# Feed-forward products of two batches as 2x2 blocks: seven block products instead of eight

### Which function is being tuned?

```python
q  = layernorm(q_x,  ln_q_g,  ln_q_b)  @ Wq.T            # (8, 512, 512)
kv = layernorm(kv_x, ln_kv_g, ln_kv_b) @ Wkv.T           # (8, 120, 1024)
attn = softmax(einsum('bhqd,bhkd->bhqk', q, k) * scale)
x = q_x + (attn @ v) @ Wo.T + bo
h = silu(x @ W1.T + b1)                                  # (8, 512, 2048)
x = x + h @ W2.T + b2
```

### What was edited?

Two batches are taken together (4 pairs). In the first product, the two halves of the hidden rows and the two halves of D make a 2x2 block matrix of weights, and the halves of D by the two batches make a 2x2 block matrix on the right; in the second, W2 and the hidden values are cut alike. Each 2x2 by 2x2 product is made of seven block products on sums and differences of the blocks (with a few additions of results) instead of eight. So for each pair there are 8 units u of the first product with 42 matmuls each, and then 56 units (7 products by 8 u) of the second with 6 each.

The seven left blocks of the weights are sums and differences of blocks of W1 and W2. They are prepared once: raw blocks are loaded, GpSimd forms four sums, ScalarE writes the high part and GpSimd or VectorE the low part of the seven blocks to one buffer (`stage`), and that is stored to a DRAM scratch tensor. For W1 this is done during the attention stage, one u per batch from batch 1 on and the last in the tail; for W2 during the first product of pair 0, one u beside each of its 8 units. From then on the weights are not resident: for every pair, each u of the first product and each two units of the second load theirs from DRAM scratch to a ring of eight slots. The right-hand sides (x and hidden values) get their sums on GpSimd (for pair 0 x on VectorE), and are split on ScalarE and VectorE. The hidden units that ran among the last attention slots are gone.

```diff
+PREP_ADD = {2: "S1", 3: "S3", 5: "S2", 6: "S4"}
+PREP_HI = {3: slice(0, 3), 8: slice(3, 7)}
+PREP_LO = {12: (0, 1), 13: (2, 3), 14: (4, 5), 15: (6,)}
...
+DOWN = [1, 5, 6, 2, 7, 3, 4]
+UNITS = len(DOWN) * QUADS
...
+T_RING = 4
+T_FROM = {1: 0, 5: 0, 6: 0, 2: 2, 7: 1, 3: 3, 4: 2}
...
+    w1_scr = nc.dram_tensor("w1_scratch", [QUADS, P, 7, 512], F32).ap()
+    w2_scr = nc.dram_tensor("w2_scratch", [7, P, QUADS, 512], F32).ap()
...
+        stage = placed(prepared, "stage", [P, 7, 512], F32R)
...
+        t_hi, t_lo = sl("t_hi", [P, T_RING, NQ], F32R), sl("t_lo", [P, T_RING, NQ], F32R)
+        y_buf = sl("y_buf", [P, 4, 2, NQ])
+        x_raw = sl("x_raw", [P, 2, 2, 2 * NQ])
+        x_left = sl("x_left", [P, 7, 2, 2 * NQ], F32R)
+        ring = sl("ring", [P, 8, 1024], F32R)
+        h = sl("h", [P, QUADS, 4, NQ])
+        w_copy, z1_copy, z2_copy = (sl(n, [P, NQ]) for n in ("w_copy", "z1_copy", "z2_copy"))
...
+            def store_prepared(n):
+                sp.wait_ge(prep_lo, 7 * (n + 1))
+                sp.dma_start(w1_scr[n], stage[:, :, :].bitcast(F32)).then_inc(prep_stored, 16)
...
+            def load_a(p, u):
+                slot, _ = loads["A", p, u]
+                sp.dma_start(ring[:, slot, :].bitcast(F32), w1_scr[u, :, 2:4, :].rearrange("p j n -> p (j n)")).then_inc(ring_loaded[slot], 16)
+            def load_b(p, u):
+                slot, _ = loads["B", p, u]
+                to = ring[:, slot:slot + 3, :].rearrange("p c n -> p (c n)").bitcast(F32)
+                sp.dma_start(to[:, 0:1024], w1_scr[u, :, 0:2, :].rearrange("p j n -> p (j n)")).then_inc(ring_loaded[slot], 16)
+                sp.dma_start(to[:, 1024:2560], w1_scr[u, :, 4:7, :].rearrange("p j n -> p (j n)")).then_inc(ring_loaded[slot], 16)
+            def load_c(p, c):
+                slot, _ = loads["C", p, c]
+                i, at = DOWN[c // 4], 2 * (c % 4)
+                sp.dma_start(ring[:, slot, :].bitcast(F32), w2_scr[LEFT[i], :, at:at + 2, :].rearrange("p u n -> p (u n)")).then_inc(ring_loaded[slot], 16)
...
+            for p in range(PAIRS):
+                if p == 0:
+                    store_prepared(QUADS - 1)
+                    load_raw(QUADS + 1)
+                for u in range(QUADS):
+                    if u + 2 < QUADS:
+                        sp.wait_ge(p2_mm, QUADS * p + u + 1)
+                        if p == 0:
+                            sp.wait_ge(prep_stored, 16 * (u + 3 + 1))
+                        load_a(p, u + 2)
+                    if p == 0:
+                        n = QUADS + u
+                        sp.wait_ge(prep_lo, 7 * QUADS + 2 * (u + 1))
+                        sp.dma_start(w2_scr[:, :, u, :].rearrange("j p n -> p j n"), stage[:, :, :].bitcast(F32)).then_inc(prep_stored, 16)
+                        if n + 2 < 2 * QUADS:
+                            load_raw(n + 2)
+                    if u + 2 < QUADS:
+                        sp.wait_ge(x_mm, 4 * (QUADS * p + u + 1))
+                        load_b(p, u + 2)
...
+                if p == 0:
+                    sp.wait_ge(prep_stored, 16 * (2 * QUADS + 1))
+                    for c in range(5):
+                        load_c(p, c)
...
+            def prepare(i, s):
+                if s in PREP_ADD:
+                    name = PREP_ADD[s]
+                    if name == "S1":
+                        pool.wait_ge(raw_loaded[0], 32 * i)
+                    if name == "S2":
+                        pool.wait_ge(prep_add, 4 * i - 3)
+                    if name == "S4":
+                        pool.wait_ge(prep_add, 4 * i - 1)
+                    add(0, name).then_inc(prep_add, 1)
+                for j in PREP_LO.get(s, ()):
+                    pool.wait_ge(prep_hi, 2 * i - (1 if j < 3 else 0))
+                    pool.tensor_tensor(stage[:, j, 256:512], comb[0][:, j + 1, :], stage[:, j, 0:256].bitcast(F32), ALU.subtract).then_inc(prep_lo, 1)
...
-                    if tail and s in TAIL_HIDDEN:
-                        for m, k in units(TAIL_HIDDEN, s, sum(LAST_HIDDEN.values())):
-                            if m == 2 and k == 0:
-                                pe.wait_ge(exp_done, B * SLOTS)
-                            hidden_unit(0, m, k)
...
-            def ffn(b):
-                first = is_at(b, 0)
-                for m in range(FT + 1):
-                    if m < FT and not (first and m < 3):
-                        for k in range(KT):
-                            hidden_unit(b, m, k)
-                    if m > 0:
-                        f = m - 1
-                        _, _, w2_hi, w2_lo = ffn_w[f]
-                        pe.wait_ge(h_ready, b * FT + f + 1)
-                        for o in range(KT):
-                            if f == 0 and not first:
-                                pe.wait_ge(y_done, (b - 1) * KT + o + 1)
-                            elif f == 0 and o >= 2:
-                                pe.wait_ge(x2_evac, B * KT - 3 + o)
-                            mm = product(acc2[o][:, :], w2_hi[:, o * P:(o + 1) * P], w2_lo[:, o * P:(o + 1) * P],
-                                         h_hi[:, f % 2, :], h_lo[:, f % 2, :], f == 0, f == FT - 1)
-                            if f == FT - 1:
-                                mm.then_inc(f2_mm, 1)
-                        if first and f == 0:
-                            mm.then_inc(h0_used, 1)
-            ffn(0)
-            with pe.Fori(1, B) as b:
-                ffn(b)
+            def left_times_right(p, u, i, out, start):
+                for kk in range(2):
+                    hi, lo = left1(p, u, i, 0, kk), left1(p, u, i, 1, kk)
+                    columns = slice(kk * NQ, (kk + 1) * NQ)
+                    mm = product(out[:, :], hi, lo, x_left[:, XT[i], 0, columns], x_left[:, XT[i], 1, columns],
+                                 start and kk == 0, kk == 1, not start)
+                return mm
+            def wait_ring(key):
+                slot, count = loads[key]
+                pe.wait_ge(ring_loaded[slot], count)
+            def p5(p, u):
+                wait_ring(("A", p, u))
+                if u >= 2:
+                    pe.wait_ge(z2_copied, QUADS * p + u - 1)
+                elif p > 0:
+                    pe.wait_ge(y_done, 4 * p - 1)
+                else:
+                    pe.wait_ge(exp_done, B * SLOTS)
+                if u == 0:
+                    pe.wait_ge(xr_ready, 7 * (p + 1))
+                left_times_right(p, u, 5, z_bank[u % 2], True).then_inc(p5_mm, 1)
+            def p2(p, u):
+                if u >= 2:
+                    pe.wait_ge(w_copied, QUADS * p + u - 1)
+                elif p > 0:
+                    pe.wait_ge(y_done, 4 * p - 3)
+                left_times_right(p, u, 2, w_bank[u % 2], True).then_inc(p2_mm, 1)
+            def up_unit(p, n):
+                i, u = DOWN[n // QUADS], n % QUADS
+                outs = z_bank if i in (5, 3) else w_bank if i == 2 else y_bank
+                if n % 2 == 0:
+                    wait_ring(("C", p, n // 2))
+                if u == 0:
...
+                pe.wait_ge(r_ready, UNITS * p + n + 1)
+                t = n % T_RING
+                for o in range(2):
+                    mm = product(outs[o][:, :], left2(p, n, 0, o), left2(p, n, 1, o), t_hi[:, t, :], t_lo[:, t, :],
+                                 u == 0 and i in (1, 5, 2), u == QUADS - 1, i in (6, 7, 3, 4))
+                mm.then_inc(t_used, 1)
+            for p in range(PAIRS):
+                p5(p, 0)
+                p2(p, 0)
+                for u in range(QUADS):
+                    x, q = x_bank[u % 2], QUADS * p + u
+                    if u >= 2:
+                        pe.wait_ge(h_done, 32 * p + 4 * (u - 1))
+                    elif p > 0:
+                        pe.wait_ge(h_done, 32 * p)
+                    elif u == 1:
+                        pe.wait_ge(o_ready, B * NG)
+                    wait_ring(("B", p, u))
+                    left_times_right(p, u, 1, x, True).then_inc(x_mm, 1)
+                    pe.wait_ge(z1_copied, q + 1)
+                    left_times_right(p, u, 3, z_bank[u % 2], False).then_inc(p3_mm, 1)
+                    pe.wait_ge(c_done, 3 * q + 1)
+                    left_times_right(p, u, 6, x, False).then_inc(x_mm, 1)
+                    if u + 1 < QUADS:
+                        p5(p, u + 1)
+                    elif p > 0:
+                        up_unit(p, 0)
+                    pe.wait_ge(c_done, 3 * q + 2)
+                    left_times_right(p, u, 7, x, False).then_inc(x_mm, 1)
+                    if u + 1 < QUADS:
+                        p2(p, u + 1)
+                    elif p > 0:
+                        up_unit(p, 1)
+                    pe.wait_ge(c_done, 3 * q + 3)
+                    left_times_right(p, u, 4, x, False).then_inc(x_mm, 1)
+                for n in range(0 if p == 0 else 2, UNITS):
+                    up_unit(p, n)
...
+            def prepare_high(i, s):
+                if s in PREP_HI:
```

(200 more changed lines are left out.)

361 lines of the change are left out of this document (248 added, 113 removed).

### What did one profiled run look like?

How to read it: one execution, slowest core, us unless ns; L and a number is a source line. 1 busy time by engine, 2 the same in 40 slices (tenths; PEclk the granted TensorE clock), 3 DMA queues, 4 the chain that set the end, 5 groups by cost and what they waited for, 6 DMA issues and landing times.

```text
span 1128.3 us, 16213 instructions
## 1 busy us (share of the span) xinstructions
PE 1106.7 (98%) x5516; PEld 897.7 (80%) x5516; DVE 540.4 (48%) x1016; ACT 411.4 (36%) x1405; POOL 199.8 (18%) x192
## 2 busy tenths in 40 slices
PE   6999999999999999999999999999999999999998
PEld 5777777787777777888888888888888888888887
DVE  6986877878878674444114214124114124114222
ACT  3258887877878882321111111111111111111110
POOL 6325445455455330000000000000000000000000
PEclk8999999999999999999999999999999999999999
DMA  7443232331431433233002002002002001101000
GB/s 219 156 138 107 76 120 93 97 120 58 123 129 47 155 113 112 94 131 113 1 1 112 0 0 112 0 0 106 5 0 77 34 0 74 37 0 46 28 0 37
DMA packets 49541, 80.98 MB, mean 72 GB/s; under 512 B 21035, under 2 KB 21035, under 8 KB 47467
## 3 DMA queue, kind: packets, MB, share of 16 engines
q1 hardware_dynamic: 49515, 80.65, 21.7%
HBM read 49.57 MB, written 22.68 MB: 64 GB/s over the span
## 4 chain that ended last, share of the span: by engine, by line
PE 88%; DVE 6%; ACT 3%; issue 1%; DMA 0%; POOL 0%; SPq 0%; DVEq 0%; ACTq 0%; POOLq 0%
PE bank L415 26%; PE bank L417 25%; PE bank L416 25%; PE bank L541 5%; PE bank L561 4%; PE bank L579 2%; ACT probs L755 2%; PE bank L426 2%; DVE x_tok L800 1%; DVE neg_max L905 1%; DVE q_pair L816 1%; ACT q_pair L706 1%; DVE q_pair L813 1%; DVE q_pair L821 0%; DMA probs_t<-in_ctx 0%
## 5 line engine op out<-in xcount | busy, mean ns | idle before, releaser
L725 ACT ACTIVATE h_f<-bank,vec 128x512 f32<-128x512 f32 x128 | 88.2, 690 | 581.7 <-PE bank L417 581.7
L883 DVE CAST h_hi<-h_f 128x512 fp32r<-128x512 f32 x128 | 54.6, 426 | 473.2 <-ACT h_f L725 471.2
L755 ACT ACTIVATE probs<-bank,neg_max 128x120 f32<-128x120 f32 x512 | 177.8, 363 | 63.8 <-DVE neg_max L905 61.6
L415 PE MATMUL bank<-x_hi,w_hi 128*128 128x512 f32 x512 | 199.7, 390 | 0.0
L416 PE MATMUL bank<-x_hi,w_lo 128*128 128x512 f32 x512 | 199.2, 389 | 0.0
L417 PE MATMUL bank<-x_lo,w_hi 128*128 128x512 f32 x512 | 199.2, 389 | 0.0
L415 PE MATMUL bank<-h_hi,w_hi 128*128 128x512 f32 x512 | 199.2, 389 | 0.0
L416 PE MATMUL bank<-h_hi,w_lo 128*128 128x512 f32 x512 | 199.2, 389 | 0.0
L417 PE MATMUL bank<-h_lo,w_hi 128*128 128x512 f32 x512 | 199.2, 389 | 0.0
L396 POOL TENSOR_TENSOR probs<-probs,row_inv 128x480 f32<-128x480 f32 x128 | 127.1, 993 | 201.5 <-DVE row_inv L890 201.3
L905 DVE TENSOR_REDUCE neg_max<-bank 128x4 f32<-128x480 f32 x128 | 83.6, 653 | 63.2 <-PE bank L541 61.4
(11 more groups left out here) (100 smaller groups left out, 1306.5 us busy)
## 6 DMA issues: line engine op xcount, KB each, us to landing
x_tok<-in_x SPq DMA_DIRECT2D x8, 1024.0 KB, 5.8
xT_now<-in_xT SPq DMA_DIRECT2D x8, 1024.0 KB, 4.8
x_scratch<-x_out SPq DMA_DIRECT2D x32, 256.0 KB, 2.1
x_in<-x_scratch SPq DMA_DIRECT2D x8, 1024.0 KB, 5.3
w_raw<-in_w SPq DMA_DIRECT2D x32, 256.0 KB, 2.9
x_res<-x_in SPq DMA_DIRECT2D x8, 1024.0 KB, 4.6
out_y<-w_raw SPq DMA_DIRECT2D x32, 256.0 KB, 2.1
k_pair<-k_scratch SPq DMA_DIRECT2D x128, 60.0 KB, 2.0
```

Source lines behind the costliest of these rows:

```text
L415: pe.matmul(out, hi, moving_hi, start=start, stop=False)
L725: act.activation(h_f[:, m % 2, :], hidden_bank(b, m)[:, :], ACT.Silu, bias=vec[:, V_B1 + m:V_B1 + m + 1]).then_inc(silu_done, 1)
L755: e = act.activation(probs[:, g % 2, t, h * NK:(h + 1) * NK], s_bank[s % 2][:, h * NK:(h + 1) * NK], ACT.Exp, bias=neg_max[:, g % 2, c:c + ...
L883: dve.tensor_copy(h_hi[:, m % 2, :], h_f[:, m % 2, :]).then_inc(hhi_done, 1)
```

### What were the times without the change?

| | |
|---|---|
| time, median of 3 runs | 1132.93 us (1130.96 to 1133.43) |
| span of the profiled execution | 1128.3 us |
| TensorE busy | 1106.7 us (98%) |
| VectorE / ScalarE / GpSimd busy | 540.4 / 411.4 / 199.8 us |
| chain of waits, share of TensorE | 88% |
| DMA | 80.98 MB, 72 GB/s over the span |

### Did it help?

The edit cost 7.5% of the run time.

The changed kernel takes 1216.79 us (1213.84 to 1218.8, four runs); the kernel before took 1132.12 us in the same comparison. The ratio is 1.0749 (95% interval 1.0736 to 1.0762): 7.5% slower, 85 us. The matmul count fell as meant (5516 to 5132 in the page), but TensorE's share of the span fell from 98% to 89% and VectorE, GpSimd and the DMA do far more.

What follows compares the result with a forecast made beforehand. TensorE was taken to bound the feed-forward stage. Fewer matmuls gave -87 us and the added costs +74, so -13 us and 1120 us, range 1095 to 1149.

Steps and rivals of the forecast that it cites:

- 384 matmuls go, -87 us: Feed-forward stage: matmuls fall from 3072 to 2688 at 0.227 us each, -87 us, expected kept for pairs 1 to 3.
- Preparing W1 in the attention stage: Attention stage, where TensorE is busy for 337.89 of 340 us: the added preparation of W1 costs +3 us.
- the attention's tail: End of the attention stage: it loses the hidden units that filled it, +4 us.
- First product of pair 0: Feed-forward, pair 0: preparing and storing W2 makes each of 8 units some 15.5 us instead of 9.5, +48 us.
- clock +8: Pair 0's first product: TensorE works about 60% of the time, so its clock drops, +8 us.
- gap +10: Before pair 0's second product: the last store must land and the first chunk load, +10 us.
- the wait for the one buffer: Pair 0's first product: the next preparation waits for the only staging buffer's store, some 15.5 us per unit.
- the bytes: Pair 0's first product: 4.2 MB per unit at 289 GB/s takes 14.5 us, given as agreeing with the 15.5.
- The way to the other side: Pair 0's first product: colliding transfers, low clock, 19 us per unit or more; with longer tail about 1147 us; slower: 0.28.

### Why was the prediction wrong?

**The main cause.** The forecast was a gain of some 13 us (1120 us, range 1095 to 1149); measured was a loss of 85. The largest term that it lacked is VectorE and GpSimd taking turns in the second product. VectorE's subtraction that makes the low part of an operand reads two float32 tensors of SBUF; GpSimd's sums of the hidden values read SBUF at the same time. Alone the subtraction takes 0.69 us and such a sum 1.28 us; beside each other each takes 1.7 to 1.9 us. The timelines of the changed kernel show it, VectorE and then GpSimd around 640 us (both busy), then both around 612 us (apart). DVE is VectorE and POOL GpSimd, L1276 is the subtraction, L570 and L576 are sums; columns are start, duration and, at the end, count:

```profile
640.85 1.77 DVE L1276 TENSOR_TENSOR t_lo<-h,t_hi 128x512 fp32r<-128x512 f32 x1
642.54 1.27 DVE L1284 TENSOR_TENSOR y_buf<-bank,y_buf 128x512 f32<-128x512 f32 x2
643.74 6.90 DVE L1276 TENSOR_TENSOR t_lo<-h,t_hi 128x512 fp32r<-128x512 f32 x4
```
```profile
639.81 10.28 POOL L576 TENSOR_TENSOR h<-h 128x512 f32<-128x512 f32 x6
```
```profile
611.61 0.69 DVE L1276 TENSOR_TENSOR t_lo<-h,t_hi 128x512 fp32r<-128x512 f32 x1 [2.28 <-ACT t_hi L1043]
```
```profile
612.45 1.28 POOL L570 TENSOR_TENSOR h<-h 128x512 f32<-128x512 f32 x1 [0.74 <-DVE t_lo L1276]
```

The two additions between the slow subtractions, which take one input from PSUM, need 1.27 us for both, 0.64 each, with GpSimd just as busy: of these two forms only the one with two SBUF inputs is hit. TensorE needs one subtraction per 1.36 us (6 matmuls of 0.227), so at 1.75 us it waits. A second product took 95 us instead of 76 (88 in the last pair), +69 us over the four. With GpSimd's sums cut to 4 columns the subtraction took 692 ns, the second product 77 us and the kernel 1151.5 us, 65 less, while the weights still streamed in at 252 GB/s. With the sums of the hidden values moved to VectorE, all work kept, it took 1188.3 us, 28 less.

The Trainium skill, "SBUF — State Buffer", section "Who interferes with whom", says that a VectorE instruction with two SBUF inputs contends with a GpSimd instruction that reads SBUF, and one with at most one does not. By that rule, the traces agree: 1.77 us against 0.64. The same section calls the port pair that the two engines share an exclusive lock. Full turns would be 0.69 + 1.28 = 1.97 us for one of each; about 1.72 was measured (10.28 us for six sums), so most of the two spans, not all, was serial here.

**"384 matmuls go, -87 us, and for pairs 1 to 3 this is kept."** The count and the price of 0.227 us held: first products of pairs 1 to 3 ran in 75 to 76 us without a gap. The second half of the sentence is the step that failed. It was argued from the first product's unit of 42 matmuls, where VectorE and ScalarE have room and GpSimd is idle. The second product got no such check. The only duration at hand for VectorE's subtraction, 0.69 us, came from a stage in which GpSimd did nothing (its busy time in the kernel before is 0.00 from 600 to 1100 us), and GpSimd's new sums there were put at nothing. A pair therefore took 171 us, where the kernel before took 174 for two batches: 3 us won of the 22 hoped for.

**Preparing W1 in the attention stage, forecast +3 us, and the attention's tail, which loses its filling matmuls, forecast +4.** Both terms were mis-sized: the stretch of feed-forward matmuls began 51 us later (478 against 427 us). A batch took 47.7 us instead of 44.2, some 21 us over six batches, and 3 us had been lost ahead of them. The busy time of the added work is indeed small, 0.4 us a batch. What was missed is where its first instructions stand. In slots 2 and 3 GpSimd and ScalarE, which serve the softmax in program order, stood still until the 256 KB raw blocks had landed behind a 1.8 MB store on the same queue. Loading the raw blocks first took GpSimd's wait of 16.0 us in five batches away, and ScalarE then waited 12.1 us for the store that empties the staging buffer: 5 us gained in all. Only starting the preparation later, in slots 4 and 6, cleared both: 44.6 us a batch and 1190.0 us, 27 less than the changed kernel.

The tail is the other half, about 26 us by an estimate from the trace: from the last issue of a next x to the feed-forward stretch it took 134 us instead of 101, for nearly the same number of matmuls (623 and 618), and only 7 of the 33 belong to the two batches in it. TensorE was idle for 20.8 us of the 134, and its busy time was 113.2 us instead of 100.5, at a granted clock of 0.89 instead of 1.00. With the preparation started later the same stretch still took 122 us. Which part of it the lost filling matmuls, the preparation in the tail and the clock each cost stays open.

**First product of pair 0, forecast 15.5 us a unit and +48, clock +8, gap +10.** The period and the gap held. Stores of the prepared W2 left every 15 us, the stage took 120 us and the gap behind it 9. The granted clock did fall, to 0.86, but no cost of its own is seen beside the units: eight of 15 us are already the 120. The forecast for these was 124 + 8 + 10 = 142 us, 129 were measured. The forecast named two reasons with the same price, the wait for the one buffer and the bytes (14.5 us at 289 GB/s). The first set it: with the store cut in two, bytes unchanged, a unit took 11.5 us on the average, a stretch of 91 us ran at 347 GB/s, and the kernel took 1186.0 us in a single run, 31 less. The 289 GB/s had been measured with the DMA engines full (share 1.02), and 347 came at a share of 0.95, so 289 was no ceiling for these transfers. Which property of a transfer makes the difference is not shown.

**The way to the other side.** It was put at 1147 us, through pair 0's transfers, the clock and a longer tail. The measured time came mainly from the second products and the attention stage, and so lay outside the range; only the longer tail was named, and at a fraction of its size.

**What is left of the saving.** With GpSimd's sums cut to 4 columns, the store of W2 in two parts and the preparation of W1 later in each batch, the kernel took 1105 us, 27 below the kernel before: the saving in matmuls is real, and its price lay in what stood around them. But that kernel leaves the sums out. No kernel that does all the work was faster than the one before; the fastest measured took 1186 us. If the three changes that keep all the work (28, 31 and 27 us, each measured alone) simply added up, they would give about 1131 us, the time before. That is an estimate and was not run.

### What carries over to other kernels?

A duration is good only for the neighbours it was measured beside: before work is given to an idle GpSimd, look which VectorE instructions read two SBUF tensors at that time, and price them as turns, not as parallel. When added work goes into the slots of engines that run in program order, price the wait of its first instruction (is its load landed, its buffer stored?) apart from its busy time. A cut in the bounding engine's work pays only as far as every other engine's time per unit stays below the new unit: here 1.36 us against 1.75.

### What did the runs show of the hardware?

- A 128x512 float32 subtraction on VectorE with both inputs in SBUF took 0.69 us alone and 1.7 to 1.85 us beside GpSimd's SBUF sums; GpSimd's sum went from 1.28 us to between 1.71 and 1.86. With one input in PSUM VectorE's addition stayed at 0.64 us. ScalarE's copy of the same shape, from SBUF to SBUF, took 0.63 us on the average in the changed kernel, and still 0.63 with GpSimd's sums cut to 4 columns.
- The DMA carried 347 GB/s (reads and writes together, share 0.95) over 91 us in the run with the split store, above the 289 GB/s that a stretch of the kernel before showed with a share of 1.02.
- In the changed kernel the granted clock fell to 0.86 over the 120 us of pair 0's first product, with TensorE busy for 90.82 of them, and back to 1.00 in the first product of pair 1.
